# A fused attention and expert layer: other beginning, late head stacks in pairs, last expert output in halves, row maxima ahead of the gating on VectorE

## The chip, the cores and the metric

One Trainium2 chip, all 8 cores. The batch of 32 sequences is split, 4 to a core, and the cores do not talk to each other. The metric is the device time of the slowest core in microseconds (us). The engines are named as in the profile: PE (TensorE), DVE (VectorE), ACT (ScalarE), POOL (GpSimd) and SP (SyncE, which here only issues transfers).

## The reference

```python
xn = layernorm(x)                                  # (32, 256, 128), no scale, no shift
q, k, v = xn @ Wq.T + bq, xn @ Wk.T + bk, xn @ Wv.T + bv      # 16 heads of 8
q, k = rope(q), rope(k)
attn = softmax(q @ k.T / sqrt(8)) @ v              # per head, over 256 keys
scores = sigmoid(xn @ router.T)                    # 32 experts in 4 groups of 8
topk_idx, topk_w = route(scores + bias)            # best 2 groups, then best 4 experts; weights sum to 2.5
mixed = sum(topk_w * (silu(xn @ gate.T) * (xn @ up.T)) @ down.T)   # expert width 64
shared = (silu(xn @ sgate.T) * (xn @ sup.T)) @ sdown.T             # width 128
y = x + attn @ Wo.T + bo + mixed + shared
```

## The kernel before

A core holds 1024 tokens, worked on as two halves of T = 512 (i = 0 and 1). All operands are fp32; products that need precision are made of a rounded part and a rest, so that a projection, a gate or an up is three matmuls of 512 columns (L461 to L463).

**Expert part.** Experts are taken in pairs, with the shared expert as a pair of its own: 17 kinds for each half, so 34 units (MU). Unit m is a `gate` into the PSUM bank GB (gate_bank), a `tanh` on ACT, `gated` on DVE (L1140, frees GB: a_done), an `up` into UB (up_bank), `times_up` on DVE (L1146, frees UB: b_done), `weighted` on POOL (L936) and, some steps later, `down` into YB (L678).

**Attention part.** For each of 16 units of four heads: `maxima` (scores once, L585, into the two MXP banks) with a row maximum on DVE (`maxima`, L1109), a transpose of the maxima (L623, `turn_max`), a copy of them by DMA to a row of QM, `scores` (L601) with the maxima as an extra row, `exponentials` on ACT (L785), `values` (L616), and every second unit `out`, `back`, `wo` (division and output projection). Queries and keys are first spread into stacks of 96 rows by a product with a 0/1 matrix (`select_group`, two matmuls of 32 rows, L545 and L546). `select_first` makes those of tokens 0 to 511, four groups in MXP and SCP at once; `select_late` makes those of the other half, one group of four heads at a time in MB (misc_bank).

**Order.** Every engine runs its own list in program order, and semaphores join them. A loop over steps s = -4, -3, ... lays all lists out. Step s gives `half(s)`: even halves are gates, odd halves are ups, and a step in PAUSES has neither. In a step PE takes gate or up first, then first selections, late projections, maxima (even s), scores (odd s), the uses of MB, downs, values and turn_max. Other tables name the steps of rarer work: SELECT_STEPS, PROJECT_STEPS, ROUND_STEPS, W_STEPS (the transpose of the routing weights, `weights`). The routing of the first half of the tokens is parts 0 to 7 of `route` on DVE, one part in each of the first steps; that of the second half, `route_late`, is spread over DVE and POOL from ROUTE_STEP on.

**Beginning.** DVE takes statistics of x, ACT the square root, DVE a reciprocal and one Newton step, then DVE and ACT normalise 8 blocks of 128 tokens; PE, after 7 warming products with the identity from `tab`, transposes them; ACT rounds them (`keep_x`) and DVE takes the rest (`rest_x`); PE projects q and k, then v and the router. DVE's `rope` is a product with cos, one with sin and their sum, all in SBUF.

**End.** ACT copies YB to yt with a bias (`keep_y`), PE transposes it, DVE adds it to x, SP stores.

Of the kernel before, what the change touches and what calls it, by code (L numbers as in the profile page):

```python
# [20 lines left out]
E = 32  # L21
# [20 lines left out]

WQ, WQS, WK, WKS, WV, WR, WEND = 0, D, 2 * D, 3 * D, 4 * D, 5 * D, 5 * D + E
# [14 lines left out]
PAUSES = (1,2,4,6,10,69)  # L58
QM_SLOTS = 6
FILL = 3  # L60
FILL_STEPS = (-3,-2,-1)
PROJECT_STEPS = (2,3,5,7)
ROUND_STEPS = (8,10)
GATED_FIRST = range(0, 200)
WIDE_SLOTS = 4
WARM = 7
ROUTE_PARTS = 8
ROUTING = 16
LATE_ROUTING = 20
ROUTE_STEP = 10  # L70
# [5 lines left out]
WEIGHT_LAG = 4  # L76
DOWN_LAG = 6
Y_STEP = 46
W_STEPS = (4,30)
SELECT_STEPS = (11,12,13,14,15,20,21,22)  # L80
SPREAD_STEP = 9
# [31 lines left out]
def program(nc, x, moe_w, attn_w, wo_w, biases, router_b, table, select, out):  # L113
# [39 lines left out]
    def turns_at(s):  # L153
# [3 lines left out]
        uses += [("select", n) for n in range(2 * GROUPS) if SELECT_STEPS[n] == s]  # L157
# [23 lines left out]

    LAST_Y = ("y", NT - 1)
# [8 lines left out]
    assert len(misc) == NT + 2 * GROUPS + AU // 2 + 2 * B + NT - 1  # L191

    with ExitStack() as stack:
# [30 lines left out]
        eps = sb("eps", [P, 1])  # L224
# [3 lines left out]
        unused = sb("unused", [P, 2])  # L228
# [7 lines left out]
        first_rope = chain[:, CHAIN - 4:CHAIN, :]  # L236
        ropea, ropeb = (first_rope[:, 0, :], first_rope[:, 2, :]), (first_rope[:, 1, :], first_rope[:, 3, :])
        ropesum = ropea
# [47 lines left out]
        eps_set = sem("eps_set")  # L286
# [11 lines left out]
        std_done = sem("std_done")  # L298
# [10 lines left out]
        late_done = sem("late_done")  # L309
        turned = sem("turned")  # L310
# [24 lines left out]
        routed = [sem(f"routed{n}") for n in range(2)]  # L335
        routed_late = sem("routed_late")
# [26 lines left out]
        def _(sp):  # L363
# [7 lines left out]
            def spread_heads(n):  # L371
                b, f = divmod(n, GROUPS // 2)
                i, j = divmod(b, NB)
                if i:
                    sp.wait_ge(misc_used, misc["select", 2 * f + 1] + 1)
                else:
                    sp.wait_ge(sel_used, f + 1)
# [28 lines left out]
            def store(b):  # L406

                sp.wait_ge(misc_used, max(misc["wo", b], misc.get(("y", b // NB), 0)) + 1)
                if b // NB == NT - 1:
                    sp.wait_ge(y_added, 1)  # L410
                sp.dma_start(blocks_of(out_rows, b * L, L), batches(x_all[:, b * QB:(b + 1) * QB, :])).then_inc(stored, 16)
# [4 lines left out]
            sp.dma_start(rbias[:, :], router_b.rearrange("(a c) -> a c", a=1).broadcast_to([P, E])).then_inc(rbias_in, 16)  # L416
            load_experts(1)
# [36 lines left out]
        def _(pe):  # L454
            def warm(n, bank):
                for _ in range(n):
                    pe.matmul(bank[:, 0:P], ident, ident, start=True, stop=True)  # L457
# [20 lines left out]
            def values_in():  # L478

                pe.wait_ge(x2_done, NT)  # L480
                for a in range(NTB):
# [37 lines left out]
            def turn(use, emit):  # L519
                if use == LAST_Y:  # L520

                    pe.wait_ge(a_done, MU)
                    emit(use[1], GB).then_inc(y_turned, 1)
# [24 lines left out]
            def select_first(n):  # L548
# [3 lines left out]
                for f, banks in enumerate((MXP, SCP)):  # L552
                    if n:
                        pe.wait_ge(sel_used, f + 1)
                    else:
                        pe.wait_ge(rope_done, 2 * (f + 1))
# [7 lines left out]
            def select_late(k):  # L564
                n, g = divmod(k, GROUPS)
                pe.wait_ge(qk2_done, 2 + n + 1)
                select_group(n, g, MB[:, :], 0)
                return select_group(n, g, MB[:, :], 1)

            def maxima(a):  # L570
# [7 lines left out]
                elif hp == 0:  # L578
                    pe.wait_ge(misc_used, misc["select", GROUPS + g] + 1)
# [63 lines left out]
            def turn_y(i, to=MB):  # L643
                pe.wait_ge(y_done, i + 1)
                for a in range(NA):
                    last = pe.transpose(to[:, a * P:(a + 1) * P], yt[:, a * P:(a + 1) * P], ident)
                return last

            TURNS = {"select": select_late, "w": weights, "out": turn_out, "back": turn_back, "wo": project_out, "y": turn_y}
# [29 lines left out]

            pe.wait_ge(tab_in, 16)  # L680


            warm(WARM, MB)
# [3 lines left out]
            project(0, 0)  # L687
            project(0, 1)
            values_in()
            for s in STEPS:  # L690
                q = half(s)
                if 0 <= q < 2 * MU:
                    (up if q % 2 else gate)(q // 2)
                if q in (1, 3):
                    select_first(q // 2)
                if s in PROJECT_STEPS:
                    project_late(PROJECT_STEPS.index(s))
                if s in FILL_STEPS:
                    warm(FILL, YB)
# [18 lines left out]
        def _(act):  # L718
# [8 lines left out]

            def normalise(i):
                for a in OWN[i][0]:
# [21 lines left out]
            def keep_selected(n, f):  # L751
# [5 lines left out]
                else:  # L757
                    act.activation(place, src, ACT.Copy).then_inc(sel_used, 1)

# [34 lines left out]
            def tanh(m):  # L794
# [4 lines left out]
                if CHAIN - 4 <= m < CHAIN:  # L799
# [3 lines left out]
            def keep_y(i):  # L803
# [4 lines left out]
                act.activation(yt[:, :], YB[:, :], ACT.Identity, bias=bias[:, BO:BO + 1]).then_inc(y_done, 1)  # L808
# [7 lines left out]
            act.wait_ge(eps_set, 1)  # L816
            act.activation(unused[:, 0:1], eps[:, :], ACT.Sqrt)
            act.wait_ge(var_done, 1)
            act.activation(tmpb[:, :], var[:, :], ACT.Sqrt, bias=eps[:, :]).then_inc(std_done, 1)
            act.wait_ge(wa_in, 16)  # L820
            act.activation(wa[:, 0, :], wa_raw, ACT.Copy).then_inc(wa1_done, 1)
            act.activation(unused[:, 1:2], eps[:, :], ACT.Tanh)
            act.wait_ge(shift_done, 1)
            for i in range(NT):
                normalise(i)
            for i in range(NT):
                keep_x(i)
            split_first(0)
            split_first(1)
            round_qk(0, 0)  # L830
# [407 lines left out]
```

## Time and profile before

| | us |
|---|---|
| median of 3 runs, slowest core | 185.81 |
| lowest of them | 185.33 |
| the profiled execution's own time | 184.2 |
| its span on core 1, the slowest (others 180.0 to 182.1) | 182.4 |
| PE busy | 162.2 |
| DVE, ACT, POOL busy | 110.5, 89.8, 75.8 |

The span is that from the first to the last instruction; 1.8 us of the execution lie around it. PE is busy for 89% of it. Its idle time lies ahead of 10 us, in pieces between 20 and 58 us, and in the last 4 us; from 60 to 175 us it shows none. Durations of neighbouring PE rows overlap, since matmuls are pipelined; what one costs is the distance from its start to the next one's.

### The profile page before, as it was taken

The page shows a single profiled execution, that of the slowest core. Times are in us where ns is not written, and L with a number is a line of the kernel's source. Part 1 is how long each engine was busy: PE and PEld are TensorE (multiplying, and loading weights), DVE is VectorE, ACT ScalarE, POOL GpSimd, SP SyncE. Part 2 cuts the span into 40 slices and gives each one's busy share as a digit, 9 for nine tenths or more (in the row PEclk, how much of TensorE's full clock was granted, in tenths as well). Part 3 has the DMA queues.
Part 4 walks back from the last instruction along what each step waited for, and adds up shares of the span by engine and source line. Part 5 has one row for each costly group of instructions (what it writes and reads, how often), then busy time and mean ns, then how long its engine had stood idle before and what let it go on. Part 6 is the DMA issues. An engine that isn't in the chain of part 4 may idle for free.

```text
span 182.4 us, 3496 instructions; the slowest of 8 cores (180.0 to 182.4 us)
## 1 busy us (share of the span) xinstructions
PE 162.2 (89%) x928; PEld 105.3 (58%) x928; DVE 110.5 (61%) x250; ACT 89.8 (49%) x149; POOL 75.8 (42%) x73
## 2 busy tenths in 40 slices
PE   0079897696999999999999999999999999999991
PEld 0077765374554565656756765676577567557340
DVE  1455997966665567756655785576568558735012
ACT  0375486348565446545654344554353456444430
POOL 8415820369853444436595223322223325222200
PEclk9999999999999999999999999999999999999999
DMA  3869202008593191414005721300287300000001
GB/s 91 210 187 328 92 5 61 25 15 205 124 215 97 33 265 25 115 46 111 10 14 150 193 52 47 112 1 29 78 199 190 76 2 1 4 1 0 0 0 61
DMA packets 9986, 15.83 MB, mean 87 GB/s; under 512 B 1584, under 2 KB 4528, under 8 KB 9840
## 3 DMA queue, kind: packets, MB, share of 16 engines
q1 hardware_dynamic: 8720, 14.59, 30.1%
q10 hardware_dynamic: 1248, 1.02, 2.3%
q8 instruction: 9, 0.15, 0.4%
q14 instruction: 9, 0.07, 0.1%
HBM read 13.31 MB, written 0.66 MB: 77 GB/s over the span
## 4 chain that ended last, share of the span: by engine, by line
PE 80%; issue 5%; DMA 5%; DVE 4%; ACT 4%; ACTq 1%; DVEq 0%
PE y_bank L678 16%; PE misc_bank L616 9%; PE max_banks L585 9%; PE score_banks L601 7%; PE up_bank L461 5%; DMA tab<-table 5%; PE gate_bank L461 5%; PE up_bank L463 4%; PE gate_bank L463 4%; PE up_bank L462 4%; PE gate_bank L462 4%; PE misc_bank L628 2%; PE misc_bank L457 2%; PE misc_bank L545 2%; DVE MX L1109 1%
## 5 line engine op out<-in xcount | busy, mean ns | idle before, releaser
L936 POOL TENSOR_TENSOR chain<-chain,WB 128x512 f32<-128x512 f32 x32 | 40.9, 1282 | 50.4 <-DVE chain L1146 50.4
L1146 DVE SCALAR_TENSOR_TENSOR chain<-chain,up_bank 128x512 f32<-128x512 f32 x34 | 23.3, 686 | 37.5 <-PE up_bank L463 37.5
L1109 DVE TENSOR_REDUCE MX<-max_banks 128x4 f32<-128x1024 f32 x32 | 39.0, 1218 | 1.9 <-PE max_banks L585 1.9
L801 ACT ACTIVATE chain<-gate_bank 128x512 f32<-128x512 f32 x34 | 20.3, 597 | 33.1 <-PE gate_bank L463 33.0
L678 PE MATMUL y_bank<-chain,wd 128*128 128x512 f32 x68 | 35.1, 600 | 0.0
L785 ACT ACTIVATE PT<-score_banks 128x1024 f32<-128x1024 f32 x30 | 30.6, 1020 | 1.4 <-PE score_banks L601 1.4
L1140 DVE SCALAR_TENSOR_TENSOR chain<-chain,gate_bank 128x512 f32<-128x512 f32 x34 | 23.3, 686 | 9.0 <-ACT chain L801 8.3
L585 PE MATMUL max_banks<-KS,QM 96*128 96x256 f32 x128 | 21.3, 288 | 4.1 <-DVE MX L1109 2.3
L585 PEld LDWEIGHTS max_banks<-KS,QM 96*128 96x128 f32 x128 | 18.2, 188 | 9.9 <-issue 8.7
L885 POOL TENSOR_TENSOR wm<-stage,wm 128x256 fp32r<-128x256 f32 x12 | 8.8, 734 | 25.9 <-ACT wm L726 25.9
L461 PE MATMUL up_bank<-xs,wm 128*128 128x512 f32 x34 | 18.7, 551 | 0.8 <-ACT V L770 0.8
L601 PE MATMUL score_banks<-QM,KS 97*128 97x512 f32 x60 | 18.8, 395 | 0.0
L616 PE MATMUL misc_bank<-PT,V 128*9 128x256 f32 x256 | 16.8, 380 | 0.3 <-ACT KS L762 0.3
L461 PE MATMUL gate_bank<-xs,wm 128*128 128x512 f32 x34 | 14.6, 430 | 0.3 <-DVE chain L1140 0.3
L616 PEld LDWEIGHTS misc_bank<-PT,V 128*9 128x9 f32 x256 | 5.5, 89 | 15.5 <-issue 12.1
L678 PEld LDWEIGHTS y_bank<-chain,wd 128*128 128x128 f32 x68 | 11.5, 190 | 3.8 <-issue 2.4
L463 PE MATMUL up_bank<-xs,wm 128*128 128x512 f32 x34 | 13.5, 396 | 0.0
L463 PE MATMUL gate_bank<-xs,wm 128*128 128x512 f32 x34 | 13.4, 394 | 0.0
L462 PE MATMUL up_bank<-xs,wm 128*128 128x512 f32 x34 | 13.3, 392 | 0.0
L462 PE MATMUL gate_bank<-xs,wm 128*128 128x512 f32 x34 | 13.3, 392 | 0.0
L601 PEld LDWEIGHTS score_banks<-QM,KS 97*128 97x128 f32 x60 | 11.3, 189 | 2.6
L457 PE MATMUL misc_bank<-tab 128*128 128x128 f32 x14 | 3.3, 430 | 10.1 <-DMA tab<-table 10.1
(183 smaller groups left out, 223.9 us busy)
## 6 DMA issues: line engine op xcount, KB each, us to landing
WB<-wide SPq DMA_DIRECT2D x32, 256.0 KB, 4.4
stage<-moe_w SPq DMA_DIRECT2D x2, 768.0 KB, 11.1
QM<-QS SPq DMA_DIRECT2D x32, 48.0 KB
wd<-moe_w SPq DMA_DIRECT2D x1, 1088.0 KB, 18.4
WB<-moe_w SPq DMA_DIRECT2D x1, 640.0 KB, 10.2
y<-x_all SPq DMA_DIRECT2D x4, 128.0 KB, 1.9
PT<-attn_w SPq DMA_DIRECT2D x1, 336.0 KB, 8.0
x_all<-x SPq DMA_DIRECT2D x1, 256.0 KB, 5.8
```

The costliest lines, as they stand in the source:

```text
L461: pe.matmul(out, w1, x1, start=start, stop=False)
L462: pe.matmul(out, w2, x1, start=False, stop=False)
L463: return pe.matmul(out, w1, x2, start=False, stop=stop)
L585: last = pe.matmul(MXP[:, e * T + q * L:e * T + (q + 1) * L], QM[0:STACK, u % QM_SLOTS, 2 * hp + e, q * P:(q + 1) * P], KS[0:STACK, i, g, ...
L601: last = pe.matmul(score_bank(a)[:, kb * T:(kb + 1) * T], KS[0:ROWS, i, g, j * L + kb * P:j * L + (kb + 1) * P], QM[0:ROWS, u % QM_SLOTS, ...
L616: last = pe.matmul(MB[TILE * j:TILE * j + VW, (g % 2) * L:(g % 2 + 1) * L], V[:, b * QB + kb, GH * g + j, :], PT[:, (2 * u + j // 2) % 4, ...
L678: pe.matmul(YB[:, :], wd[:, e, :], chain[:, m % CHAIN, :], start=(e == 0), stop=(e == KINDS - 1)).then_inc(d_done, 1)
L785: act.activation(PT[:, a % 4, :], score_bank(a)[:, :], ACT.Exp, scale=1.0 / float(np.sqrt(np.float32(HD)))).then_inc(p_done, 1)
L936: pool.tensor_tensor(chain[:, m % CHAIN, :], chain[:, m % CHAIN, :], WB[:, w % WIDE_SLOTS, r % 2, :], ALU.mult).then_inc(c_done, 1)
L1109: v.tensor_reduce(MX[:, u % 2, 2 * hp:2 * hp + 2, :], MXP[:, :].rearrange("p (h q c) -> p h q c", h=2, q=QB), AX.X, ALU.max, negate=True). ...
L1140: v.scalar_tensor_tensor(ch, ch, 1.0, GB[:, :], ALU.add, ALU.mult).then_inc(a_done, 1)
L1146: v.scalar_tensor_tensor(ch, ch, 0.5, UB[:, :], ALU.mult, ALU.mult).then_inc(b_done, 1)
```

## The change

**Beginning.** The inverse root is a `pow` on POOL in place of the square root on ACT and the reciprocal on DVE, so that ACT loads one table, ahead of everything. The attention weights are rounded and split in two parts (columns 0 to 255, then the others) around ACT's normalising, and POOL does not wait for DVE's normalising any more. PE warms with 28 products of a zeroed part of V before `tab` is there. `rest_x(1)` comes after the first `rope`; the sin product and the sum of a rope work in the PSUM bank; the cast of `sel` goes from POOL to ACT and the first part of the routing from DVE to POOL (`score_first`). `values_in` is called for each half of the tokens. SP issues the second expert chunk and the down weights only once the first chunk is in.

**Steps.** PAUSES go from six to eight, and the tables of rarer steps move. The first selections stand in halves 0 and 2.

**Late stacks.** `select_late` makes two groups at once, in GB and UB; it waits for both banks and opens a step; ACT reads both, and the next gate and up wait for that.

**Last y.** `keep_y`, the transposes, the additions and the waits of the stores go by halves, the transposes in GB and UB.

**DVE.** GATED_FIRST is empty: in every step DVE takes the row maxima ahead of the routing part and of gated or times_up.

```diff
-PAUSES = (1,2,4,6,10,69)
+PAUSES = (-3, 1, 4, 14, 17, 21, 22, 73)
+FIRST_SELECTS = (0, 2)
-PROJECT_STEPS = (2,3,5,7)
-ROUND_STEPS = (8,10)
-GATED_FIRST = range(0, 200)
+PROJECT_STEPS = (1, 2, 6, 7)
+ROUND_STEPS = (9, 12)
+GATED_FIRST = ()
-WARM = 7
+WARM = 28
-WEIGHT_LAG = 4
+WEIGHT_LAG = 5
-Y_STEP = 46
-W_STEPS = (4,30)
-SELECT_STEPS = (11,12,13,14,15,20,21,22)
+Y_STEP = 52
+W_STEPS = (3, 30)
+SELECT_STEPS = (14, 17, 21, 23)
...
+            sp.wait_ge(moe_in[0], 16)
             load_experts(1)
...
-            def select_late(k):
-                n, g = divmod(k, GROUPS)
+            def select_late(k, s):
+                n, f = divmod(k, GROUPS // 2)
                 pe.wait_ge(qk2_done, 2 + n + 1)
-                select_group(n, g, MB[:, :], 0)
-                return select_group(n, g, MB[:, :], 1)
+                wait(pe, a_done, halves_before(s, 0))
+                wait(pe, b_done, halves_before(s, 1))
+                wait(pe, late_used, 2 * k)
+                for second in range(2):
+                    for e, bank in enumerate((GB, UB)):
+                        last = select_group(n, 2 * f + e, bank[:, :], second)
+                last.then_inc(late_selected, 1)
...
             def gate(m):
                 wait(pe, a_done, m)
+                wait(pe, late_used, 2 * selects_by(2 * m) - 1)
                 first(m, 0, GB, g_done)
...
                 wait(pe, b_done, m)
+                wait(pe, late_used, 2 * selects_by(2 * m + 1))
...
             for s in STEPS:
                 q = half(s)
+                if s in SELECT_STEPS:
+                    select_late(SELECT_STEPS.index(s), s)
...
+            def keep_late_selected(k):
+                n, f = divmod(k, GROUPS // 2)
+                act.wait_ge(late_selected, k + 1)
+                for e, bank in enumerate((GB, UB)):
+                    if n:
+                        act.activation(KS[:, 1, 2 * f + e, :], bank[:, :], ACT.Identity, bias=tab[:, C_ONE:C_ONE + 1]).then_inc(late_used, 1)
+                    else:
+                        act.activation(QS[:, 1, 2 * f + e, :], bank[:, :], ACT.Copy).then_inc(late_used, 1)
...
-                act.activation(yt[:, :], YB[:, :], ACT.Identity, bias=bias[:, BO:BO + 1]).then_inc(y_done, 1)
+                for n in range(2 if i else 1):
+                    part = slice(n * NH * P, (n + 1) * NH * P) if i else slice(0, T)
+                    act.activation(yt[:, part], YB[:, part], ACT.Identity, bias=bias[:, BO:BO + 1]).then_inc(y_done, 1)
...
+            pool.tensor_tensor(rstd[:, :], var[:, :], halves[:, :], ALU.pow).then_inc(root_done, 1)
+            for c in range(2):
+                cols = slice(WSPLIT[c], WSPLIT[c + 1])
+                pool.wait_ge(wa1_done, c + 1)
+                pool.tensor_tensor(wa[:, 1, cols], wa_raw[:, cols], raw(wa[:, 0, cols]), ALU.subtract).then_inc(wa2_done, 1)
...
-                v.tensor_tensor(ropesum[n], ropea[n], ropeb[n], ALU.add).then_inc(sum_done, 1)
+                v.tensor_tensor(ropesum[n], QKB[2 * n + 1][:, :], ropesum[n], ALU.add).then_inc(sum_done, 1)
```

On DVE, around steps 0 to 2, the kernel before has this order; MEMSET t and MATCH_REPLACE are part 5 of the routing, wgt and wsum its last parts, MX a row maximum:

```order
L1061 MEMSET t 128x2x4 x2
L1040 MATCH_REPLACE left<-t,sfc 128x32 x4
L1140 SCALAR_TENSOR_TENSOR chain<-chain,gate_bank 128x512
L1109 TENSOR_REDUCE MX<-max_banks 128x4
L1064 SCALAR_TENSOR_TENSOR wgt<-left,sc 128x64 x2
L1065 TENSOR_REDUCE wsum<-wgt 128x2 x2
L1067 TENSOR_SCALAR wsum<-wsum 128x2 x2
L1068 RECIPROCAL wsum<-wsum 128x2 x2
L1069 SCALAR_TENSOR_TENSOR wgt<-wgt,wsum 128x64 x2
L1109 TENSOR_REDUCE MX<-max_banks 128x4
```

The first row maximum stood behind part 5 of the routing, and the last part ahead of the second row maximum. At the same place of DVE's list the changed kernel has:

```order
L1177 TENSOR_REDUCE MX<-max_banks 128x4
L1129 MEMSET t 128x2x4 x2
L1111 MATCH_REPLACE left<-t,sfc 128x32 x4
L1216 SCALAR_TENSOR_TENSOR chain<-chain,up_bank 128x512
L1132 SCALAR_TENSOR_TENSOR wgt<-left,sc 128x64 x2
L1133 TENSOR_REDUCE wsum<-wgt 128x2 x2
L1177 TENSOR_REDUCE MX<-max_banks 128x4
L1135 TENSOR_SCALAR wsum<-wsum 128x2 x2
L1136 RECIPROCAL wsum<-wsum 128x2 x2
L1137 SCALAR_TENSOR_TENSOR wgt<-wgt,wsum 128x64 x2
L1210 SCALAR_TENSOR_TENSOR chain<-chain,gate_bank 128x512
```

Part 5 and the second times_up now stand behind the first row maximum, and the last part of the routing and a gated behind the second.

On PE the late stacks of one group stood in misc_bank between a maxima and a gate, as here, in steps 14 and 15:

```order
L585 MATMUL max_banks<-KS,QM 128x256 x4
L545 MATMUL misc_bank<-qk,sel 128x512
L546 MATMUL misc_bank<-qk,sel 128x512
L461 MATMUL gate_bank<-xs,wm 128x512
L462 MATMUL gate_bank<-xs,wm 128x512
L463 MATMUL gate_bank<-xs,wm 128x512
L601 MATMUL score_banks<-QM,KS 128x512 x2
```

In the changed kernel the last two pairs, in steps 21 to 23, stand so on PE:

```order
L605 MATMUL max_banks<-KS,QM 128x256 x4
L560 MATMUL gate_bank<-qk,sel 128x512
L560 MATMUL up_bank<-qk,sel 128x512
L561 MATMUL gate_bank<-qk,sel 128x512
L561 MATMUL up_bank<-qk,sel 128x512
L621 MATMUL score_banks<-QM,KS 128x512 x2
L605 MATMUL max_banks<-KS,QM 128x256 x4
L560 MATMUL gate_bank<-qk,sel 128x512
L560 MATMUL up_bank<-qk,sel 128x512
L561 MATMUL gate_bank<-qk,sel 128x512
L561 MATMUL up_bank<-qk,sel 128x512
L472 MATMUL gate_bank<-xs,wm 128x512
```

Each pair takes the banks of gate and up, and between the two pairs PE has one scores and one maxima.

## Rows read from the trace of the kernel before

**Rows 1.** The page's busy times: us, share of the span, instructions.

```profile
PE 162.2 (89%) x928; PEld 105.3 (58%) x928; DVE 110.5 (61%) x250; ACT 89.8 (49%) x149; POOL 75.8 (42%) x73
```

**Rows 2.** Busy time by stretch: length, engines, PEclk (granted clock), DMA share, GB/s.

```profile
30.00:35.00 5.00, 3.25 (x17) 2.49 (x17) 3.87 (x14) 2.09 (x4) 1.05 (x2) 1.00 0.17 44
...
80.00:100.00 20.00, 20.00 (x128) 12.70 (x127) 12.83 (x19) 11.26 (x20) 14.10 (x16) 1.00 0.26 68
```

**Rows 3.** Timeline of the beginning: start, duration, engine, line, [idle before <-releaser].

```profile
10.13 3.32 PE L457 MATMUL misc_bank<-tab 128*128 128x128 f32 x14 [10.13 <-DMA tab<-table]
...
12.16 1.25 ACT L730 ACTIVATE chain<-x_all,shift,rstd 128x128 f32<-128x128 f32 x3
12.91 1.64 POOL L942 TENSOR_TENSOR wa<-PT,wa 128x672 fp32r<-128x672 f32 x1 [6.11 <-DVE chain L978]
...
15.15 0.72 PE L496 MATMUL max_banks<-xs,wa 128*128 128x512 f32 x1
...
18.49 1.80 DVE L994 TENSOR_TENSOR chain<-chain 128x512 f32<-128x512 f32 x1
...
20.98 0.43 PE L461 MATMUL gate_bank<-xs,wm 128*128 128x512 f32 x1
...
21.16 1.28 POOL L890 TENSOR_TENSOR qk<-chain,qk 128x512 fp32r<-128x512 f32 x1 [0.40 <-ACT qk L744]
...
21.71 1.28 DVE L994 TENSOR_TENSOR chain<-chain 128x512 f32<-128x512 f32 x1
```

**Rows 4.** POOL by line and shape: a small two-operand instruction; busy us, mean ns.

```profile
L910 POOL TENSOR_TENSOR gs<-top 128x16 f32<-128x16 f32 x1 | 0.2, 213 | 0.0
```

**Rows 5.** Timeline, first stacks to the routing weights.

```profile
23.58 0.50 PE L545 MATMUL max_banks<-qk,sel 32*128 32x512 f32 x2
...
24.25 0.94 PE L457 MATMUL y_bank<-tab 128*128 128x128 f32 x6
...
25.57 6.85 SPq L384 DMA_DIRECT2D QM<-QS  x8
...
29.16 0.08 DVE L1061 MEMSET t<- 128x8 f32 x2
...
29.90 0.18 DVE L1040 MATCH_REPLACE8 left<-t,sfc 128x32 f32<-128x32 f32 x1
...
30.90 0.71 PE L585 MATMUL max_banks<-KS,QM 96*128 96x256 f32 x4 [0.93 <-ACT KS L756]
...
31.81 1.22 DVE L1109 TENSOR_REDUCE MX<-max_banks 128x4 f32<-128x1024 f32 x1
...
34.12 0.36 DVE L1069 SCALAR_TENSOR_TENSOR wgt<-wgt,wsum 128x64 f32<-128x64 f32 x2
...
37.09 0.60 PE L536 MATMUL misc_bank<-tab,wgt 128*32 128x128 f32 x4
```

**Rows 6.** Timeline around the late stacks: one selection, what follows, a gate and its gated.

```profile
47.17 0.50 PE L545 MATMUL misc_bank<-qk,sel 32*128 32x512 f32 x1
...
47.83 0.27 PE L623 MATMUL max_banks<-tab,MX 128*8 128x128 f32 x1
...
50.44 0.51 PE L461 MATMUL gate_bank<-xs,wm 128*128 128x512 f32 x1
50.61 0.60 ACT L762 ACTIVATE QS<-misc_bank 128x512 fp32r<-128x512 f32 x1 [0.39 <-PE misc_bank L546]
...
52.27 0.69 DVE L1140 SCALAR_TENSOR_TENSOR chain<-chain,gate_bank 128x512 f32<-128x512 f32 x1
```

**Rows 7.** Timeline of a short pair of steps far in: a maxima and the next one.

```profile
104.03 0.67 PE L585 MATMUL max_banks<-KS,QM 96*128 96x256 f32 x4
...
107.24 0.64 PE L585 MATMUL max_banks<-KS,QM 96*128 96x256 f32 x4
```

**Rows 8.** Timeline of the end: last y, its transposes, the first store.

```profile
177.56 0.69 ACT L808 ACTIVATE yt<-y_bank,bias 128x512 f32<-128x512 f32 x1 [0.44 <-PE y_bank L678]
178.39 0.63 PE L646 MATMUL gate_bank<-tab,yt 128*128 128x128 f32 x4 [0.34 <-ACT yt L808]
...
179.90 0.83 SPq L411 DMA_DIRECT2D y<-x_all  x2
```

More of the change, by code:

```diff
@@ L180, in expert_split_at, with halves_before, selects_by @@
         return e if q % 2 == 0 and CHUNKS[2] <= e < KINDS else None
+    def halves_before(s, odd):
+        return sum(half(k) % 2 == odd and 0 <= half(k) < 2 * MU for k in range(FIRST, s))
+    def selects_by(q):
+        return sum(half(s) <= q if half(s) != NONE else halves_before(s, 0) + halves_before(s, 1) <= q for s in SELECT_STEPS)
     LAST_Y = ("y", NT - 1)
@@ L454, in _, with warm @@
         def _(pe):
-            def warm(n, bank):
-                for _ in range(n):
-                    pe.matmul(bank[:, 0:P], ident, ident, start=True, stop=True)
+            def warm(n, bank, square):
+                for k in range(n):
+                    pe.matmul(bank[:, (k % 4) * P:(k % 4 + 1) * P], square, square, start=True, stop=True)
             def product(out, w1, w2, x1, x2, start=True, stop=True):
@@ L476, in turn_x, with values_in @@
                 last.then_inc(xt_done, 1)
-            def values_in():
-                pe.wait_ge(x2_done, NT)
-                for a in range(NTB):
+            def values_in(i):
+                pe.wait_ge(x2_done, i + 1)
+                for a in range(i * NA, (i + 1) * NA):
                     x1, x2 = x_cols(a * P, a * P + P)
@@ L520, in turn @@
                 if use == LAST_Y:
-                    pe.wait_ge(a_done, MU)
-                    emit(use[1], GB).then_inc(y_turned, 1)
+                    pe.wait_ge(b_done, MU)
+                    for n, bank in enumerate((GB, UB)):
+                        pe.wait_ge(y_done, NT + n)
+                        for a in range(n * NH, (n + 1) * NH):
+                            last = pe.transpose(bank[:, (a % NH) * P:(a % NH + 1) * P], yt[:, a * P:(a + 1) * P], ident)
+                        last.then_inc(y_turned, 1)
                     return
@@ L1130, in add @@
                 if use == LAST_Y:
-                    v.wait_ge(y_turned, 1)
-                    v.tensor_tensor(rows, GB[:, 0:n * D], rows, ALU.add).then_inc(y_added, 1)
+                    for n, bank in enumerate((GB, UB)):
+                        part = x_all[:, a0 + n * NH:a0 + (n + 1) * NH, :].rearrange("p a c -> p (a c)")
+                        v.wait_ge(y_turned, n + 1)
+                        v.tensor_tensor(part, bank[:, 0:NH * D], part, ALU.add).then_inc(y_added, 1)
                 else:
@@ L1163, in _ @@
[L1163 to L1170 removed]
+                statistics(i)
@@ L1171, in _ @@
+            scales()
             for i in range(NT):
                 normalise(i)
-            for i in range(NT):
-                rest_x(i)
-            v.wait_ge(v_clear, 2)
+            rest_x(0)
+            v.wait_ge(trig_in, 16)
+            v.wait_ge(bias_in, 16)
+            rope(0)
+            rest_x(1)
+            rope(1)
+            v.wait_ge(v_clear, 1)
+            v.wait_ge(v_first, 1)
             v.memset(V[:, :, :, HD:HD + 1], 1.0).then_inc(v_ones, 1)
             v.wait_ge(tab_in, 16)
-            v.wait_ge(trig_in, 16)
```

170 lines of the change are left out of this document (87 added, 83 removed).

## The prediction

> **What bounds it now.** I read the page first: PE is busy for 162.2 of 182.4 us, no other engine for over 111 [rows 1]. Then the stretches: far in, PE is busy for all of 20 us at a granted clock of 1.00, which is the level of 2.4 GHz, while DVE, ACT and POOL have 30 to 44% free [rows 2]. So only three things can shorten the run: less PE work, an earlier start of it, and fewer of its waits between 20 and 58 us (1.75 us in the five from 30 us on, [rows 2]). A delay on another engine counts only where PE stands behind it. So I went through the lists of the changed kernel step by step, with durations of before, and noted where PE would wait. I give the path as distances from the same work before.
>
> **Beginning.** Before, PE begins 14 warming instructions when the table lands, at 10.13, and they last 3.32 us, 0.24 each; six of the same kind take 0.94 later [rows 3, 5]. The normalised blocks are there by about 12.6 (the first of ACT's three, 12.16 + 0.42, [rows 3]), so PE's transposes wait for its own warming until 13.45. After, 56 such instructions begin at about 2 us. At 0.24 throughout they would end at 15.3, with 5.4 us at that pace and the rest at the later one at 11 to 12.7. Before, the products follow at full pace from 15.70, which is 5.5 us after PE's first work. I take the second. The root: `pow` has no row. Its lower bound is 0.21, a small two-operand POOL instruction [rows 4], its upper bound, as a guess of the kind of the longest one at hand, 1.64 at 12.91 [rows 3]; I take 0.3, since it has half the columns of the former. Sqrt, reciprocal and their hand-overs took about as much, and the saved table load only moves ACT's own blocks from 12.16 to about 11.9.
>
> A cost goes with it. POOL's first weight part (256 of 672 columns of 1.64, so 0.62 us) starts right behind `pow`, when DVE starts its Newton steps on two SBUF operands. In the trace such a DVE instruction does not run beside POOL: the sum at 21.71 lasts 1.28 and ends 0.55 after POOL's instruction of 21.16 to 22.44, where 512 columns with one operand in PSUM take 0.69 [rows 3, 6]. So I put 0.6 on the Newton steps; if so small an instruction slips in between, it is 0. The Trainium skill ("SBUF — State Buffer", section "SBUF: two separate sides") states the same as an exclusive lock, held for a whole instruction by whoever comes first; it speaks against splitting the weights there, and by it the term is the 0.6, without it the sum below is 0.6 lower.
>
> Transposes then start at 12.6, the first projection at about 14.15 in place of 15.15 [rows 3], and the first gate at 19.95 in place of 20.98. The sums of `rope` fall from 1.80 and 1.28 to about 0.69 each, since one operand lies in PSUM, and the sum of q no longer stands behind the second rest: the first stacks start at about 20.65 in place of 23.58 [rows 5], 2.9 us earlier.
>
> **First maxima.** They need the spread copies of q. The first of SP's eight issues came at 25.57, and maxima started 5.3 later, at 30.90, when the last stack was also just out [rows 5]. After, ACT has read the first stack at about 22.8, so maxima start at 28.15, 2.75 earlier, but PE has nothing left to do from 26.1 on. And DVE now stands behind them: before, part 5 and a times_up were done by then. After, from DVE's start on the first maximum (0.91 behind PE's, [rows 5]) to the end of the routing there are two maxima (1.13 each from start to start), part 5 (0.9, from 29.16 to 30.08), parts 6 and 7 and a times_up (0.61). Before, one maximum and parts 6 and 7 took 2.67, from 31.81 to 34.48 [rows 5], so those parts 1.54. Together 5.3 us, so 34.4. `weights` has moved one step forward and now stands ahead of the next maxima and gate on PE: PE waits for it from 32.45 to 34.45. It was reached at 37.09 before, with the routing over [rows 5]. At the gate of unit 6 (50.44 before, [rows 6]) I come to 46.2 with 2.5 us of PE work left undone (a maxima 0.49, a scores 0.47, two selections 1.56): a gain of **1.7 us**. The start gave more; the two waits took it.
>
> **Late stacks.** Eight single selections cost 0.66 each from start to start [rows 6] and 0.12 at the change of shape ahead, 6.2 in all. Four matmuls in two banks at once cost 0.67, going by the first stacks, where eight do [rows 5]. So pairs save 3.1 us of PE, and with them goes a wait of 0.5 near 58 us. What is new is that GB and UB have to be empty at the start of a pair, and are read by ACT before gate and up go on. ACT starts 0.83 behind the selection and takes 0.48 and 0.60 [rows 6], so the banks are free 2.0 us after it. What PE has beside that is little:
> Step 14: gated ends 2.58 after its gate (1.83 to its start, 0.69, hand-over; [rows 6]), PE has 2.05 of work: 0.55, and I put 0.8, since 16 small maxima of the late routing now stand on DVE two steps ahead. Behind the pair only a maxima (0.49): 0.9.
> Step 17: the gate of step 16 is followed by maxima, which DVE takes first, so gated ends 3.4 after the gate; PE has 2.1: 1.25.
> Step 21: the up of step 20 likewise; DVE's maximum delays times_up to 3.45 after the up, and PE has 1.2: 2.2. With times_up first it would be 1.85, so 0.65.
> Step 23: the second key pair waits for ACT's reads of the first: 0.6; then the gate for its own read: 0.95.
> Together 6.7 us. Net: 6.7 - 3.1 - 0.5 = **+3.1 us**. The bounds: at least 1.9 of these cannot be covered by any order (those behind the pairs), which makes the stage -1.7; with a further 0.5 at each of six waits it is +6.
>
> **Far in.** A pair of steps with nothing beside gate, up, maxima, scores and down lasts 3.2 [rows 7], so the next up starts 2.52 after maxima. times_up, behind the maximum, ends 0.91 + 1.13 + 0.69 = 2.73 [rows 5, 6], with 0.03 more for this stretch 2.76 after maxima, 0.06 more for PE: a wait of 0.3, in the two such pairs, which have neither values nor an output projection: **+0.6**. All other pairs are at least 2.96 long and hide it. POOL's weighting is delayed by the same 1.6 us and hidden by its lag of several steps.
>
> **End.** Before, yt starts at 177.56, takes 0.69, and the two stores are issued from 179.90 on, 0.83 for both [rows 8]. After, PE ends with a down rather than with the output projection, 0.25 later with the same work, but an idle 0.25 goes since downs cover the last division. By halves the second yt ends at +0.85, its two transposes and the addition at +1.9, and the last store is issued at +2.0 where it was at +2.75: with rounding **-0.9** (bounds 0 and -1.2).
>
> **Other edits.** SP's wait for the first expert chunk (in at about 12.3) holds back only the second chunk and the down weights; behind them in SP's list stand the spread copies at 22.8, and the transfers are over by about 20. The router's first part on POOL (0.75) sits between two rests with time to spare. These cost nothing.
>
> **Sum.** -1.7 + 3.1 + 0.6 - 0.9 = +1.1. From the execution's own 184.2 (span 182.4 and 1.8 around it) this gives 185.3; the median shown lies 1.6 above that execution, so **186.9 us**. About 2% (3.7 us) is what a measurement here can tell from no change, so this is no change.
>
> **Rivals.** (1) The waits of the pairs and of DVE's order are covered: ACT and DVE have room, and stages with waits often close up. Then only the uncoverable 1.9 is left, and the routing's wait falls to nothing: -3.7 - 3.1 - 0.5 + 1.9 - 0.9 = -6.3, or about 179.5; with half of the rest waited, 182. For it: before, the same work ran from 60 us on without a wait of PE, the stretch shown among it [rows 2]. Against it: the list order is fixed, and b_done of step 20 cannot come ahead of the maximum. (2) Slower: far in, maxima first makes the up bank the bound. It decides from 2.96 us between maxima and release on; I have 2.82. A quarter of a us more, and all 19 pairs of steps wait some 0.3: +5.7 - 0.6, so 192. For it: the margin is 0.14; against it: all terms of the 2.82 are measured ones [rows 5, 6]. (3) The paired selections do not run beside each other in GB and UB: 2.6 comes back, 189.5. The first stacks speak against it [rows 5].
>
> **Chances.** Forecast 0.55, (1) 0.25, (2) 0.12, (3) 0.08. The range takes in most of (1) and (3): 181.0 to 190.5. It leaves out the lower part of (1), some 0.08, and (2). Faster by over 2% (below 182.1) means most of (1): 0.2; slower (above 189.5) is (2) and half of (3): 0.16; within 0.64.
>
> **What would show it.** Right: first projection at about 14.1, first maxima at 28; PE idle ahead of `weights` for about 2 us; PE idle ahead of the third pair of late selections, released by times_up; selections of four in 0.67; PE without idle time from 77 us on but for two waits of 0.3; stores issued 2 us after yt starts. Wrong: a PE with under 3 us of waits between 45 and 78 us (rival 1), or with waits for times_up in every pair of steps (rival 2), or a first projection later than 15.

## The result, and the profile after

The changed kernel takes 196.08 us (median of 4 runs, 194.84 to 196.55) against 185.81 us before: a ratio of 1.055, 95% interval 1.052 to 1.059. It is slower by some 10 us, and above the forecast's upper end of 190.5. The recorded median before, 186.76, takes in one slow execution of 201.88 us, which the ratio leaves out.

Its profiled execution took 195.92 us. The page's first and second part, of core 4, the slowest; the columns of the first are those of [rows 1], and in the second each digit is a fortieth of the span:

```profile
PE 173.2 (89%) x970; PEld 114.5 (59%) x970; DVE 107.0 (55%) x244; ACT 89.2 (46%) x149; POOL 77.3 (40%) x77
...
PEclk9996999969996998559999999999999999999998
```

PE is busy for 11 us more than before [rows 1]. The longer warm-up adds 6.1 of them (9.43 for 3.32) and the pairs take some 3.1 away by the forecast's figure, which leaves 8. The second row points to where these come from: the granted clock, which was 1.00 in the stretches of [rows 2], has holes, and in them every product takes longer. Each core has its own set of holes:

```profile
core 0: 191.2 us, clock 0.952
...
core 3: 193.3 us, clock 0.942
core 4: 194.3 us, clock 0.942
core 5: 187.7 us, clock 0.969
```

Before, the mean clocks were 0.996 to 1.000 and the spans 180.0 to 182.4. Now the core with the fewest holes is the fastest. The stretches of core 4 (columns as in [rows 2]):

```profile
10.00:15.00 5.00, 2.00 (x17) 1.60 (x15) 2.39 (x9) 1.77 (x5) 3.00 (x3) 0.99 0.38 120
15.00:20.00 5.00, 4.82 (x18) 4.06 (x18) 2.55 (x4) 2.78 (x5) 2.66 (x3) 0.67 0.93 276
30.00:35.00 5.00, 4.28 (x20) 3.11 (x20) 3.61 (x17) 2.28 (x4) 0.00 (x0) 1.00 0.16 39
35.00:40.00 5.00, 2.53 (x13) 1.94 (x13) 3.69 (x10) 0.74 (x2) 3.14 (x3) 0.88 0.06 14
...
75.00:80.00 5.00, 3.66 (x12) 2.62 (x14) 2.61 (x16) 2.23 (x3) 1.56 (x2) 0.64 0.00 0
80.00:85.00 5.00, 3.96 (x11) 2.16 (x7) 1.71 (x3) 2.48 (x4) 0.46 (x1) 0.50 0.00 0
...
80.00:100.00 20.00, 18.95 (x100) 11.30 (x97) 10.01 (x17) 10.37 (x18) 7.04 (x10) 0.83 0.16 38
100.00:120.00 20.00, 19.77 (x123) 12.58 (x125) 12.63 (x17) 9.70 (x15) 11.58 (x11) 1.00 0.36 94
```

0.50 is the lower of the two levels, 1.2 GHz. From 80 to 85 us the whole stretch runs at it. The next rows are PE's, from the first stage behind the routing to the last late pair; the bracket gives the idle time ahead and what ended it:

```profile
36.66 0.60 PE L551 MATMUL misc_bank<-tab,wgt 128*32 128x128 f32 x4 [1.59 <-DVE wgt L1137]
...
38.24 0.71 PE L605 MATMUL max_banks<-KS,QM 96*128 96x256 f32 x4 [0.88 <-ACT NM L816]
38.79 0.59 PE L472 MATMUL gate_bank<-xs,wm 128*128 128x512 f32 x1
39.18 0.63 PE L473 MATMUL gate_bank<-xs,wm 128*128 128x512 f32 x1
39.61 0.63 PE L474 MATMUL gate_bank<-xs,wm 128*128 128x512 f32 x1
...
42.91 0.39 PE L472 MATMUL gate_bank<-xs,wm 128*128 128x512 f32 x1
43.14 0.39 PE L473 MATMUL gate_bank<-xs,wm 128*128 128x512 f32 x1
...
56.66 0.47 PE L560 MATMUL gate_bank<-qk,sel 32*128 32x512 f32 x1 [0.80 <-DVE chain L1210]
...
57.32 0.74 PE L605 MATMUL max_banks<-KS,QM 96*128 96x256 f32 x4
58.82 0.47 PE L472 MATMUL up_bank<-xs,wm 128*128 128x512 f32 x1 [0.77 <-ACT QS L798]
...
66.53 0.47 PE L560 MATMUL gate_bank<-qk,sel 32*128 32x512 f32 x1 [1.52 <-DVE chain L1210]
...
76.34 0.73 PE L560 MATMUL gate_bank<-qk,sel 32*128 32x512 f32 x1 [2.25 <-DVE chain L1216]
...
79.49 0.79 PE L560 MATMUL gate_bank<-qk,sel 32*128 32x512 f32 x1
...
81.75 0.77 PE L472 MATMUL gate_bank<-xs,wm 128*128 128x512 f32 x1 [1.04 <-ACT KS L796]
```

The waits for the routing weights and around the pairs are forecast ones, and near the forecast sizes; 0.88 at 38.24 was not forecast. Nor was what follows them. The three products of the gate at 38.79 start 0.39 to 0.43 apart and last 0.59 to 0.63; those of the gate at 42.91 start 0.23 apart and last 0.39. On this core the clock fell behind the waits of 1.59 and 0.88, and likewise behind 0.80 and 0.77, and behind 2.25. The other cores have the same waits and not all of the same falls (last section).

The beginning of the same core, beside [rows 3]:

```profile
9.63 0.17 DVE L1039 SCALAR_TENSOR_TENSOR var<-var,tmpa 128x8 f32<-128x8 f32 x1
9.94 1.67 POOL L988 TENSOR_TENSOR rstd<-var,halves 128x8 f32<-128x8 f32 x1 [3.10 <-DVE var L1039]
11.58 0.72 POOL L992 TENSOR_TENSOR wa<-PT,wa 128x256 fp32r<-128x256 f32 x1
11.72 0.61 DVE L1041 SCALAR_TENSOR_TENSOR tmpb<-rstd 128x8 f32<-128x8 f32 x1 [1.92 <-POOL rstd L988]
12.43 0.17 DVE L1042 TENSOR_TENSOR tmpb<-tmpb,var 128x8 f32<-128x8 f32 x1
...
13.05 1.36 DVE L1048 TENSOR_SCALAR chain<-x_all,mean,rstd 128x128 f32<-128x128 f32 x5
...
14.05 0.63 PE L486 MATMUL gate_bank<-tab,chain 128*128 128x128 f32 x4 [2.68 <-DVE chain L1048]
...
15.93 0.78 PE L507 MATMUL max_banks<-xs,wa 128*128 128x512 f32 x1
...
22.54 0.43 PE L472 MATMUL gate_bank<-xs,wm 128*128 128x512 f32 x1
```

The first gate is 1.6 us later than at 20.98 [rows 3], not 1 us earlier. `pow` takes 1.67 us for 8 columns, and PE waits 2.68 us for the normalised blocks and then begins its projections at 1.2 GHz. The tokens of half the cores land some 2 us later than those of the others, before and after: DVE's statistics begin at 4.3 to 4.5 us on four cores and at 6.1 to 7.0 on four others before, at 4.6 to 4.7 and 6.2 to 6.8 after. On the four early cores of this execution the first gate is at 18.9 to 19.0, on the late ones at 21.8 to 22.8; before, it was at 18.5 to 19.0 and 19.8 to 21.0.

The end, beside [rows 8]:

```profile
189.86 0.84 ACT L850 ACTIVATE yt<-y_bank,bias 128x256 f32<-128x256 f32 x2 [2.81 <-PE y_bank L700]
...
191.50 0.83 SPq L421 DMA_DIRECT2D y<-x_all  x2
```

The stores are issued from 1.64 us after yt starts on; before it was 179.90 less 177.56, 2.34. So the halves bring 0.70.

### The profile page after: what moved, and what is told of

Same layout as the page of the kernel before. It is cut to its first block, busy times and chain, and to the rows that moved or that the text cites. A ratio compares the mean times of both kernels' runs of the same rounds, so it can differ in the third digit from the quotient of the medians.

```text
span 194.3 us, 3628 instructions; the slowest of 8 cores (187.7 to 194.3 us)
## 1 busy us (share of the span) xinstructions
PE 173.2 (89%) x970; PEld 114.5 (59%) x970; DVE 107.0 (55%) x244; ACT 89.2 (46%) x149; POOL 77.3 (40%) x77
## 4 chain that ended last, share of the span: by engine, by line
PE 74%; issue 8%; DVE 5%; DMA 5%; ACT 3%; POOL 2%; SPq 1%; DVEq 0%; ACTq 0%; POOLq 0%
PE y_bank L700 14%; PE misc_bank L636 9%; PE max_banks L605 8%; PE score_banks L621 7%; PE up_bank L472 5%; PE gate_bank L472 4%; PE up_bank L474 4%; PE up_bank L473 4%; PE gate_bank L474 4%; PE gate_bank L473 4%; DMA x_all<-x 3%; PE misc_bank L648 2%; SPq L394 1%; PE gate_bank L560 1%; DMA QM<-QS 1%
## 5 line engine op out<-in xcount | busy, mean ns | idle before, releaser
L700 PE MATMUL y_bank<-chain,wd 128*128 128x512 f32 x68 | 35.6, 608 | 0.0
L605 PEld LDWEIGHTS max_banks<-KS,QM 96*128 96x128 f32 x128 | 19.0, 193 | 7.4 <-issue 5.7
L621 PE MATMUL score_banks<-QM,KS 97*128 97x512 f32 x60 | 20.4, 423 | 0.0
L472 PE MATMUL up_bank<-xs,wm 128*128 128x512 f32 x34 | 17.7, 521 | 2.4 <-POOL wm L922 1.1
L922 POOL TENSOR_TENSOR wm<-stage,wm 128x256 fp32r<-128x256 f32 x12 | 8.8, 732 | 23.6 <-ACT wm L752 23.6
L636 PE MATMUL misc_bank<-PT,V 128*9 128x256 f32 x256 | 17.8, 401 | 0.0
L472 PE MATMUL gate_bank<-xs,wm 128*128 128x512 f32 x34 | 14.6, 431 | 1.0 <-ACT KS L796 1.0
L636 PEld LDWEIGHTS misc_bank<-PT,V 128*9 128x9 f32 x256 | 5.7, 92 | 15.8 <-issue 12.7
L621 PEld LDWEIGHTS score_banks<-QM,KS 97*128 97x128 f32 x60 | 11.9, 202 | 3.7 <-issue 1.0
L474 PE MATMUL gate_bank<-xs,wm 128*128 128x512 f32 x34 | 13.9, 409 | 0.0
L473 PE MATMUL gate_bank<-xs,wm 128*128 128x512 f32 x34 | 13.8, 406 | 0.0
L472 PEld LDWEIGHTS up_bank<-xs,wm 128*128 128x128 f32 x34 | 6.5, 192 | 12.0 <-issue 11.8
L700 PEld LDWEIGHTS y_bank<-chain,wd 128*128 128x128 f32 x68 | 12.0, 194 | 2.6 <-issue 0.9
```

The source lines that it names most:

```text
L472: pe.matmul(out, w1, x1, start=start, stop=False)
L473: pe.matmul(out, w2, x1, start=False, stop=False)
L474: return pe.matmul(out, w1, x2, start=False, stop=stop)
L605: last = pe.matmul(MXP[:, e * T + q * L:e * T + (q + 1) * L], QM[0:STACK, u % QM_SLOTS, 2 * hp + e, q * P:(q + 1) * P], KS[0:STACK, i, g, ...
L621: last = pe.matmul(score_bank(a)[:, kb * T:(kb + 1) * T], KS[0:ROWS, i, g, j * L + kb * P:j * L + (kb + 1) * P], QM[0:ROWS, u % QM_SLOTS, ...
L636: last = pe.matmul(MB[TILE * j:TILE * j + VW, (g % 2) * L:(g % 2 + 1) * L], V[:, b * QB + kb, GH * g + j, :], PT[:, (2 * u + j // 2) % 4, ...
```

## The experiments

**Theory A**: the waits are short in themselves, and most of the 10 us go since the clock falls to 1.2 GHz behind them, so that the work after a wait is slow. **Theory B**: the waits and the paired banks cost the time by their own length. **Theory C**: DVE's new order costs it, with pairs or without. Each run lists span and mean clock of every core; below, "withheld" is a span times (1 - mean clock), averaged over cores and runs. It is an upper bound of what the clock took, since it also counts time in which PE had nothing to do.

**e1: the gating first again.**

```diff
-GATED_FIRST = ()
+GATED_FIRST = range(0, 200)
```

> The changed kernel with the old order on VectorE: routing, gated and times_up ahead of the row maximum in every step. Theory A (the new waits of TensorE are short in themselves, about 1 us more than before in all, and the time is lost because its clock falls to the 1.2 GHz level after them): the wait ahead of the third late pair falls from 2.25 to about 0.65 us, that ahead of the second from 1.5 to 0.5, that ahead of the routing weights to under 0.5; most stretches at the low clock go with them; 181 to 187 us. Theory B (the paired stacks in the banks of gate and up cost the time, whatever VectorE's order): waits behind the pairs and the low clock stay, 192 us or more.

186.39 us, ratio to before 1.006 (1.002 to 1.009). Mean span 182.1, withheld 4.8 (after: 191.5 and 9.6; before: 182.0 and 0.8). One table takes away nearly all of the loss. The paired stacks stay, so they alone do not cost it. The waits shrank and the falls of the clock grew fewer together, so this run does not tell A from B. On its slowest core, 7, the clock still falls at 14 to 18 us (0.63) and behind the last pair (0.50 from 70 to 75 us).

**e2: the order of after, with spare products in the waits.** Each stands on PE behind what frees its bank, so that it runs while PE would be idle (the waits in front of three of them are left out here):

```diff
@@ weights(0), maxima(2)
+                    warm(7, MB, ident)
+                    warm(4, YB, ident)
@@ select_late
+                if k == 2:
+                    wait(pe, a_done, halves_before(s, 0))
+                    warm(10, GB, ident)
+                elif k < 2:
+                    wait(pe, b_done, halves_before(s, 1))
+                    warm((3, 6)[k], UB, ident)
@@ up(7), gate(10)
+                    warm(3, MB, ident)
+                    warm(4, MB, ident)
```

> The changed kernel with TensorE's waits filled by products with the identity into a bank that is free there (7 ahead of the routing weights, 4 ahead of the third maxima, 3, 6 and 10 ahead of the first three late pairs, 3 and 4 behind the first and the last); order and all waits stay, no work is taken out. Theory A: the granted clock stays at 1.00 from 20 us on, and the time falls to 184 to 188 us although TensorE does more. Theory B (the waits themselves cost the time): no change, 194 to 197 us.

190.14 us, 1.026 (1.020 to 1.032). PE has 37 products more that do no work, yet the kernel is 5.5 us faster than after (0.0295 of 186). Theory B cannot give that. On the cores whose tokens land early the clock is held, at spans near 184; the others are granted 0.83 (cores 1, 3 and 4) or 0.66 (core 6) from 10 to 20 us, and 1.00 from there to 180:

```profile
core 2: 183.9 us, clock 1.000
...
core 6: 188.3 us, clock 0.979
core 7: 184.1 us, clock 1.000
```

**e3: the kernel before with the maxima first.**

```diff
-GATED_FIRST = range(0,200)
+GATED_FIRST = ()
```

> The kernel before with only the order on VectorE changed: row maxima ahead of the rest of a step everywhere. Theory A: its single late stacks do not wait for the banks of gate and up, so only the beginning waits longer (the routing's part behind the first maximum); 185 to 190 us, the upper end if the clock falls once there. Rival C (the order alone makes the loss): 193 us or more.

186.95 us, 1.008 (1.005 to 1.011); withheld 1.4. Theory C falls: the order alone costs 1.5 us, on a kernel whose late stacks need no empty gate and up bank. Nor does it cost the 5 us of rival (2).

**e4: after, with the gating first in step 20 only**, ahead of the third pair.

```diff
-GATED_FIRST = ()
+GATED_FIRST = (20,)
```

> The changed kernel with the old order on VectorE in step 20 alone, the step ahead of the third late pair. Theory A: the wait ahead of that pair falls from 2.25 to about 0.65 us, the low clock around it (some 10 us long at half the rate, costing about 4 us) is gone or shorter on most cores: 189 to 193 us. If only the wait counts: 1.6 us less, about 194.5.

192.47 us, 1.039 (1.031 to 1.047); withheld 6.1. The wait of 2.25 becomes one of 0.6, and the next pair then waits 0.4, which makes 1.25 us less of waiting. The time falls by 3.1 us against after's ratio (0.0165 of 186; 1.4 to 4.7 by the two intervals). Again more than the length of the wait.

**e5: after, with 40 warm-up products.**

```diff
-WARM = 28
+WARM = 40
```

> The kernel after with 40 instead of 28 products in TensorE's first warm-up, so that they reach past the wait for the Newton step on the cores whose tokens land late. Theory A (the time goes since the granted clock falls to 1.2 GHz behind TensorE's waits): on those cores 14 to 18 us is granted 1.00 instead of 0.50 to 0.62, and their first gate moves from 21.8 to 22.8 us up to 20.4 to 21.2 us; the falls further on stay, so 193 to 195.5 us. Theory B (the waits themselves cost what they last, whatever the clock): the first gate stays at 21.8 to 22.8 us and the time at 195 to 197 us.

194.4 us, 1.053 (1.046 to 1.059). From 14 to 18 us all cores are granted 1.00, and the first gates lie at 19.6 to 21.7. The late ones gain over 1 us, as A has it; the early ones lose about as much, standing behind the warm-up, and the total moves by no more than the uncertainty.

**e6: gating first, 40 warm-up products, and spare products** in the five waits that e1 has left (3, 4 and 3 ahead of pairs 0, 1 and 2, 3 in up(7), 4 in gate(10)), edited as in e2.

> The kernel after with three things: the gating ahead of the maxima in every step, as in the kernel before; 40 warm-up products; and 3, 4, 3, 3 and 4 spare products in TensorE's waits ahead of the late pairs 0, 1 and 2, of unit 7's up and of unit 10's gate. Theory A: mean granted clocks of 0.995 and above, spans of 177.5 to 180.5 us (the e1 spans less their share under the full clock), so 180.5 to 184 us, faster than the kernel before. Theory B: spare products only occupy waits that stay as long, so 185.5 to 187 us, as with the gating first alone.

182.45 us, 0.989 (0.985 to 0.993): faster than before. Mean span 180.2, withheld 0.7.

**e7: e2 with 40 warm-up products.**

```diff
-WARM = 28
+WARM = 40
```

> The kernel after in its own order (maxima first), with the spare products of the second experiment in its waits and 40 warm-up products. Theory A: granted clocks of 0.995 and above, spans of 183.5 to 185.5 us, so 186 to 188.5 us: what the waits cost by their length alone, which is the forecast's sum. Theory B: 189.5 to 190.5 us, as in the second experiment.

188.09 us, 1.021 (1.015 to 1.026). Mean span 185.9, withheld 0.5: the clock is held on all cores. The time is in theory A's range and the spans are just above it. This is after's own order, without the falls.

**e8: gating first and 40 warm-up products, no spare products in the waits.**

```diff
-GATED_FIRST = ()
+GATED_FIRST = range(0, 200)
-WARM = 28
+WARM = 40
```

> The gating first in every step and 40 warm-up products, nothing in the late pairs' waits. Theory A: the fall at 14 to 18 us goes, the one at 68 to 76 us stays, so spans of 179 to 182.5 us and 183 to 186 us. Theory B: as with the gating first alone, 185.5 to 187 us.

185.63 us, 1.003 (0.999 to 1.007). Withheld 3.7. The time lies in the ranges of both theories, so this run by itself decides nothing. The difference from e6 is spare products alone: 17 products more for PE, and 1.4% less time. That is the cleanest pair for theory A.

**e9: e6 with the root of the kernel before**, and 30 warm-up products. The same edit alone, on the kernel after, is **e11**:

```diff
-            act.activation(unused[:, :], V[:, 0, 0, 0:1], ACT.Tanh)
+            act.activation(unused[:, 0:1], V[:, 0, 0, 0:1], ACT.Sqrt)
             act.wait_ge(wa_in, 16)
             round_wa(0)
+            act.wait_ge(var_done, 1)
+            act.activation(tmpb[:, :], var[:, :], ACT.Sqrt).then_inc(root_done, 1)
+            act.activation(unused[:, 1:2], V[:, 0, 0, 0:1], ACT.Tanh)
...
-            pool.tensor_tensor(rstd[:, :], var[:, :], halves[:, :], ALU.pow).then_inc(root_done, 1)
...
                 v.wait_ge(root_done, 1)
+                link(v.reciprocal(rstd[:, :], tmpb[:, :]))
```

> The sixth experiment (gating first, spare products in the waits) with the inverse root made as in the kernel before, by ACT's square root and DVE's reciprocal, in place of pow on POOL; ACT loads the second table right behind the square root, and 30 warm-up products. If pow is what holds up the beginning on the cores whose tokens land late: from the last variance to the first normalised block 1.9 us as in the kernel before, in place of 3.4, the first gate at 19.0 to 20.0 us in place of 20.1 to 21.1, spans of 178 to 180 us, and 180.5 to 182 us. Rival: the second table load and the weights take its place and the first gate stays, 182 to 183 us.

182.34 us, 0.984 (0.979 to 0.989). First gates at 18.0 to 18.4 on early cores, 19.2 to 21.4 on late ones, where e6 has 20.1 to 21.1. The mean span falls from 180.2 to 178.4, as expected, but the time only to just above the expected 180.5 to 182, and its interval overlaps that of e6. On the profiled run's slowest core, 1, the clock falls in the beginning (0.83 from 10 to 20 us), and there the first gate, at 21.4, is no earlier.

**e10: e9 with one spare product fewer in each of the five waits** (2, 3, 2, 2, 3).

> The same with one spare product fewer in each of the five waits. If the fills reach past the waits: spans 0.5 to 1 us shorter at an unchanged clock, 180 to 181.5 us. If they are needed whole: mean granted clocks of 0.98 and below, and 182 to 184 us.

181.41 us, 0.982 (0.976 to 0.987), withheld 0.5: the best version, faster than both kernels. From e9 it cannot be told apart: the clock stays, but the mean span is 178.3 and not the expected 0.5 to 1 us shorter. Its page shows the clock row that the kernel after lacks:

```profile
span 179.2 us, 3691 instructions; the slowest of 8 cores (177.0 to 179.2 us)
...
PEclk9999999999999999999999999999999999999999
```

**e11: the kernel after with that root alone.**

> The kernel after with nothing changed but the inverse root, made by ACT and DVE as in the kernel before. If pow is to blame for the beginning: TensorE waits about 1.2 us instead of 2.7 ahead of its transposes on the late cores, the granted clock stays at 1.00 there up to 20 us, the first gate is at 19.5 to 20.7 us instead of 21.8 to 22.8, and 193 to 194.5 us, since the falls further on stay. Rival (pow takes no longer than what it replaces): 195 to 197 us.

194.34 us, 1.051 (1.044 to 1.057). On its core 1, whose tokens land late:

```profile
9.16 0.74 POOL L991 TENSOR_TENSOR wa<-PT,wa 128x256 fp32r<-128x256 f32 x1 [2.37 <-ACT wa L756]
9.32 0.60 DVE L1036 TENSOR_SCALAR mean<-mean 128x8 f32<-128x8 f32 x1
...
10.10 0.17 DVE L1038 SCALAR_TENSOR_TENSOR var<-var,tmpa 128x8 f32<-128x8 f32 x1
10.36 0.21 ACT L863 ACTIVATE tmpb<-var 128x8 f32<-128x8 f32 x1 [1.35 <-DVE var L1038]
10.59 1.28 ACT L864 ACT_TABLE_LOAD   x1
10.67 0.20 DVE L1040 RECIPROCAL rstd<-tmpb 128x8 f32<-128x8 f32 x1 [0.41 <-ACT tmpb L863]
...
11.88 1.37 DVE L1048 TENSOR_SCALAR chain<-x_all,mean,rstd 128x128 f32<-128x128 f32 x5
```

From the start of the last variance to that of DVE's first normalised block it takes 1.78 us, where `pow` took 3.42 (9.63 to 13.05). The table load lies beside DVE's steps. First gates: 17.7 to 18.2 on the early cores and 19.3 to 21.5 on the late ones, by means 1.1 and 2.0 us earlier. PE still waits 1.8 to 2.7 us ahead of its transposes on the late cores, not 1.2, as its warm-up also ends earlier there (11.08 on core 1), and on three of these four the clock still falls: 0.57 to 0.78 from 14 to 18 us. The mean span falls by 1.2 (191.5 to 190.3), and the measured time by less than its interval.

**e12: e7 with shorter fills** (4, 2, 2, 4, 6, 2, 2 spare products, 36 in the warm-up).

> The order of the kernel after (maxima first) with shorter fills: 4, 2, 2, 4, 6, 2 and 2 spare products for 7, 4, 3, 6, 10, 3 and 4, and 36 warm-up products. If the fills of the seventh experiment reach past the waits and cost time by themselves: spans of 183 to 185 us at clocks of 0.985 and above, 185.5 to 187.5 us, nearer to the forecast's sum of 186.9. If they are needed whole: falls of the clock come back, 188.5 to 191 us.

190.03 us, 1.026 (1.019 to 1.033). The time is in the range of the second case, the spans near the first. On seven cores of the profiled run the clock stays (0.996 and above), at spans of 183.5 to 186.3, though waits of 0.3 to 0.9 are left open in the fills. On the slowest, 5, it falls behind the last pair (0.83 from 70 to 80 us), and in two of the other runs the slowest core has a mean clock of 0.977; these cores set the time. The mean span, 185.4, is 0.5 below e7's, with a shorter warm-up too, so the fills of e7 cost little by themselves. What e7 and e12 have above the kernel before are, for the most part, waits.

## Why the prediction was wrong, point by point

**The step that failed is the sum.** It took the waits of PE as so many us to be added to a work that otherwise runs as before, at the granted clock of 1.00 of [rows 2]. The waits came, and the work after them ran at 1.2 GHz. No rival had it. 6.7 us of new waits were forecast, all within some 25 us, and the forecast did not ask at which clock the work between them goes on. The rows of before did not answer that either: its core 1 has ten waits between 22 and 59 us, 6.2 us together, and is granted 1.00 all through them. The longest is this:

```profile
45.37 0.71 PE L585 MATMUL max_banks<-KS,QM 96*128 96x256 f32 x4 [1.47 <-DVE MX L1109]
```

They did show two paces, 0.24 for one warming product and 0.16 for the same kind later [rows 3, 5].

The means of all cores tell the shares. Before, the mean span is 181.5 (with e5 to e12; 182.0 with e1 to e4), after 191.5: about +10. With the clock held in after's own order it is 185.4 to 185.9 (e12, e7). The longer warm-up of e7 does not bias this, since the mean first gate is at 20.9 there and at 20.7 after. So about 6 of the 10 us are the clock's, and the other 4 are what the forecast had at +1.1. By another reckoning the clock has more: over the 32 core spans of after a span rises by 0.97 us for each us withheld, and that straight line meets the full clock at 182.2. Why it ends below e7 and e12 stays open; slow work may cover part of a wait.

**Beginning (forecast -1.7).** The warm-up ended at 11.37, in the forecast's 11 to 12.7, and the sum of a rope takes 0.69. The root failed: "I take 0.3" was taken from an instruction of other operations [rows 4]; `pow` measured 1.67, just past the upper bound of 1.64. Nor did what it replaces take "about as much": in e11's rows square root, reciprocal and hand-overs take 0.60 (10.27 to 10.87). Without `pow` the first gate of e11 comes 1.1 to 2.0 us earlier. The port lock came, near the forecast 0.6: DVE's first Newton step, at 11.72 beside POOL's weight part of 11.58 to 12.30, takes 0.61 where the next takes 0.17, so 0.44. e11 moves the weight part under DVE's statistics, and there it blocks another step (0.60 at 9.32). That is the Trainium skill's rule ("SBUF — State Buffer", section "SBUF: two separate sides") of a lock held for a whole instruction; the trace agrees with 0.61 and 0.60 against 0.17. The first projection came at 15.93, past the 15 that the forecast itself named as a sign of being wrong. With `pow` and a fall of the clock the first gate came 2.6 us later than forecast, 1.2 later where the clock was held (21.16 on the slowest core of e7, forecast 19.95).

**First maxima and the routing.** From the first gate to the first maxima it took 7.94 us (30.48), forecast 8.2; the wait at `weights` was 1.59, forecast 2.0. Two waits behind it were not in the forecast: 0.88 for a copy of the maxima (38.24), and 1.07 of an up for POOL, at 48.81. In the first, ACT copies the routing weights (0.59 at 37.35) ahead of the maxima; before, the wait at this place was 0.51 (36.54). For the second POOL's rows of after show why, its list standing behind the routing weights:

```profile
36.72 2.14 POOL L941 TENSOR_TENSOR WB<-WB,tab 128x512 f32<-128x512 f32 x2 [11.48 <-DVE wgt L1137]
...
47.87 0.72 POOL L922 TENSOR_TENSOR wm<-stage,wm 128x256 fp32r<-128x256 f32 x1
```

The expert's rest that the up needs (L922) comes last in a queue that begins when DVE has the weights, 2.0 us later than before (34.69), of which the beginning makes 1.6. The forecast followed DVE and PE there, not POOL. These two and the 1.2 of the beginning, 3.2 us together, are of the size of what the forecast lacks at the full clock; no run took them away one by one.

**Late stacks (+3.1).** Step 14: 0.80 and 0.77 (forecast 0.8, 0.9); step 17: 1.52 (1.25); step 21: 2.25 (2.2); step 23: none ahead, with ACT's read hidden at the low clock (0.6; 0.4 in e4), and 1.04 (0.95) behind. A pair takes 0.66 (56.66 to 57.32), forecast 0.67, so rival (3) is out. Rival (1), covered waits, is out in after, and half true of e1: with gating first the waits ahead of the pairs are 0.6, 0.9, 0.6 and 0.4.

**Far in (+0.6).** One wait of 0.2 for times_up behind 88 us, where two of 0.3 were forecast. **End (-0.9).** -0.70. The second store is issued about 0.4 behind the first, so 2.05 behind yt, as forecast (2.0); 2.75 less 2.0 is 0.75, and the sum took 0.9.

## What to carry to other kernels

A wait of TensorE can have two prices: its length, and the clock of the work that follows it. So a forecast that adds short waits to a stage has to say at which clock the stage goes on, and where the rows of the kernel before do not show it, as here, it needs a rival for the lower one; and before a reordering is given up, spare products in its waits show which of the two it pays. An operation without a row should be put at the upper bound when the path waits for it.

## What the runs showed of the hardware

The clock can fall behind waits that are short in themselves when they come close together. On core 4 of after, 0.80 and 0.77 with 1.39 us of work between them (56.66 to 58.82) were followed by 1.2 GHz from about 59.2 to 62.8, while 1.52 at 66.53 was not followed by a fall, nor 1.22 at 30.48. The 2.25 at 76.34 was. The eight cores of that execution, which have nearly the same waits, differ: behind 1.59 and 0.88 the clock fell on cores 1 to 4 and stayed at 1.00 on 0, 5, 6 and 7; behind 0.80 and 0.77 it fell on 2, 3, 4 and 7; behind the wait of 1.5 only on 7 (1.49 at 62.76); behind 2.25 on seven, within a us, and on core 2 only around the 0.37 and 1.03 that came after it. What decides it on a core, no run here shows. On core 4 of e1 PE waited 0.60, 0.37 and 1.03 us, ahead of 67.29, 69.53 and 71.29, and the stretches there show the fall:

```profile
65.00:70.00 5.00, 4.03 (x23) 2.58 (x21) 4.00 (x19) 2.83 (x6) 1.97 (x2) 1.00 0.22 50
70.00:75.00 5.00, 3.97 (x18) 1.55 (x19) 1.56 (x3) 3.07 (x5) 0.46 (x1) 0.77 0.04 10
```

The Trainium skill ("TensorE: Matmul & The Clock Gate", section "A second HAM failure mode: psum-queue depth-cycling") tells of a kernel in which TensorE idles in small pieces between groups of products, often enough that its clock goes to and fro between the two levels; the trace agrees with the 0.80 and 0.77. Once fallen, the clock stayed down from 76.4 to 87.0 on core 4, with the wait of 1.04 between. And products of zeros raise it as those of the identity do: the last 28 warm-up instructions on e11's core 1 take 3.29 us from 7.79 on, 0.12 each, where those of [rows 3] take 0.24.
